# Moving the norm of each attention output behind the last row maximum of the step

## The edit

In a step that also has row maxima to take (mid), that isn't one of the last two steps and has no feed-forward batch in it, statistics, moments, variance and scaling of unit i-1's norm are issued at slot 15 and no longer at 11, 11, 12 and 13. That holds in steps 1 to 9 and 13 to 17. The residual add stays in slot 11. On the other engines nothing is moved.

```diff
+        BEHIND_MAXIMA = 15
+        def norm_behind(stage, i, lo, mid):
+            return BEHIND_MAXIMA if mid and i not in NO_PREP and ff_batch(i, lo) is None else norm_slot(stage, i)
...
                         if j == norm_slot(ADD_RESIDUAL, i) and tail:
                             add_residual(i - 1)
-                        if j == norm_slot(ADD_RESIDUAL, i) and tail:
+                        if j == norm_behind(ADD_RESIDUAL, i, lo, mid) and tail:
                             residual_stats(i - 1)
-                        if j == norm_slot(ADD_RESIDUAL, i) and tail:
+                        if j == norm_behind(ADD_RESIDUAL, i, lo, mid) and tail:
                             residual_moments(i - 1)
-                        if j == norm_slot(TAKE_VAR, i) and tail:
+                        if j == norm_behind(TAKE_VAR, i, lo, mid) and tail:
                             residual_var(i - 1)
-                        if j == norm_slot(APPLY_NORM, i) and tail:
+                        if j == norm_behind(APPLY_NORM, i, lo, mid) and tail:
                             norm_residual(i - 1)
```

## The program it belongs to

```python
scores = q @ k.T / sqrt(8)           # per batch and head, 256 x 256, with a mask
attn = softmax(scores)
a = (attn @ v) @ Wo + bo
x = (x + a - mean(x + a)) * rsqrt(var(x + a) + 1e-5)
# attentions 1 and 2 (counted from 0) also: x = x * gain + bias
```

## Where the time went without the edit

| | |
|---|---|
| time, median of 3 runs | 734.66 us (731.74 to 737.09) |
| the profiled execution | 735.88 us, span 734.2 us |
| TensorE busy | 592.7 us (81%) |
| VectorE busy | 499.0 us (68%) |
| ScalarE busy | 328.2 us (45%) |
| GpSimd busy | 199.3 us (27%) |
| chain that ended last, by engine | PE 47%; DVE 24%; issue 11%; DMA 8%; POOL 5% |
| from 50 to 235 us (185 us of steps) | PE 174.32 us busy, DVE 160.47 us, granted clock 0.97 |

### One profiled run, no edit

One profiled execution on the slowest core, in us unless ns is written; L12 is line 12 of the kernel. 1 busy time (PEld: TensorE's weight loads), 2 busy tenths in 40 slices (PEclk: granted clock), 3 DMA queues, 4 the chain that ended last, 5 costly groups with the idle time before them and its releaser, 6 DMA issues.

```text
span 734.2 us, 15188 instructions
## 1 busy us (share of the span) xinstructions
PE 592.7 (81%) x5394; PEld 416.7 (57%) x5394; DVE 499.0 (68%) x1783; ACT 328.2 (45%) x698; POOL 199.3 (27%) x249
## 2 busy tenths in 40 slices
PE   3789999999999897558999026799999996438994
PEld 2457665555555565448999013466655553227993
DVE  3756899998888847883435237767989963575434
ACT  2155665666666663203444012366666664003440
POOL 6011110122222113147560584401111001006411
PEclk9588999999999979969999657899999999556997
DMA  3544644323333045116782144423422211002311
GB/s 110 126 117 106 150 111 115 97 55 85 93 85 85 2 131 171 30 22 141 207 247 53 45 110 115 116 68 81 97 66 66 70 48 42 29 1 65 100 40 29
DMA packets 67085, 64.69 MB, mean 88 GB/s; under 512 B 8169, under 2 KB 61090, under 8 KB 64418
## 3 DMA queue, kind: packets, MB, share of 16 engines
q1 hardware_dynamic: 64082, 57.68, 29.7%
q0 software_dynamic: 2928, 6.04, 3.9%
HBM read 51.14 MB, written 12.06 MB: 86 GB/s over the span
## 4 chain that ended last, share of the span: by engine, by line
PE 47%; DVE 24%; issue 11%; DMA 8%; POOL 5%; ACT 3%; SPq 2%; DVEq 0%; POOLq 0%; ACTq 0%
PE ps L802 5%; DMA stackK<-k_parts_dram 5%; PE ps L1081 5%; PE ps L780 4%; PE ps L823 4%; DVE ps L1579 4%; PE ps L1095 3%; PE ps L809 3%; PE ps L1189 2%; POOL arena L2334 2%; PE ps L1152 2%; DVE mx L1583 2%; PE ps L1163 2%; PE ps L839 2%; PE ps L786 2%
## 5 line engine op out<-in xcount | busy, mean ns | idle before, releaser
L1327 ACT ACTIVATE arena<-ps 128x512 f32<-128x512 f32 (+1 forms) x320 | 173.7, 553 | 82.3 <-PE ps L809 70.1
L780 PE MATMUL ps<-stackK,stackQ 73*128 73x256 bf16 (+1 forms) x640 | 120.9, 275 | 20.3 <-DMA stackK<-k_parts_dram 16.6
L1583 DVE TENSOR_REDUCE mx<-ps 128x2 f32<-128x256 f32 (+1 forms) x192 | 110.1, 596 | 37.1 <-PE ps L786 30.9
L802 PE MATMUL ps<-stackQ,stackK 76*128 76x256 bf16 (+1 forms) x640 | 120.6, 271 | 5.7 <-DMA stackQ<-mT 5.7
L1579 DVE CUSTOM_DVE_ANT_0 ps<-ps,given 128x256 f32<-128x256 f32 x256 | 101.1, 452 | 4.3 <-PE ps L780 3.7
L823 PE MATMUL ps<-arena,v_aug 128*32 128x256 f32 (+1 forms) x1280 | 96.3, 374 | 1.9 <-ACT arena L1327 1.1
L780 PEld LDWEIGHTS ps<-stackK,stackQ 73*128 73x128 bf16 x640 | 64.1, 103 | 50.2 <-DMA stackK<-k_parts_dram 18.4
L802 PEld LDWEIGHTS ps<-stackQ,stackK 76*128 76x128 bf16 x640 | 52.1, 101 | 60.8 <-issue 27.2
L2308 POOL TENSOR_TENSOR rstd<-var_eps,neg_half 128x2 f32<-128x2 f32 x36 | 25.4, 705 | 202.6 <-DVE var_eps L1640 202.5
L2319 POOL DMA_INDIRECT slot_rows<-x_dram,tok x40 | 45.3, 1132 | 37.3 <-DVE tok L1877 27.0
L2257 POOL TENSOR_TENSOR q_parts<-q_rest,q_parts 128x256 bf16<-128x256 f32 x20 | 13.4, 670 | 135.5 <-ACT q_parts L1319 135.5
(11 more groups left out here) (312 smaller groups left out, 1114.8 us busy)
## 6 DMA issues: line engine op xcount, KB each, us to landing
stackQ<-q_parts_dram SPq DMA_DIRECT2D x54, 192.0 KB
stackK<-k_parts_dram SPq DMA_DIRECT2D x18, 576.0 KB
q_parts_dram<-q_parts SPq DMA_DIRECT2D x60, 64.0 KB
k_parts_dram<-k_parts SPq DMA_DIRECT2D x18, 192.0 KB, 2.1
slot_y_dram<-y_rows SPq DMA_DIRECT2D x32, 80.0 KB, 2.4
wg_b<-in_L_ffn_wg SPq DMA_DIRECT2D x8, 256.0 KB, 3.9
wu_b<-in_L_ffn_wu SPq DMA_DIRECT2D x8, 256.0 KB, 4.7
wd_b<-in_L_ffn_wd SPq DMA_DIRECT2D x8, 256.0 KB, 5.8
```

What stands on the lines that cost most here:

```text
L780: mm = pe.matmul(psM[:, at % 3, j * S:j * S + kw], stackQ[0:KEY_ROWS, buf, h, qb * P:(qb + 1) * P], stackK[0:KEY_ROWS, buf, h, 0:kw], star ...
L802: mm = pe.matmul(psE[:, at % 3, i * S + q0:(i + 1) * S], stackK[:, buf, h, kb * P:(kb + 1) * P], stackQ[0:ALL_ROWS, buf, h, q0:S], start=n ...
L1327: act.activation(probsT[:, unit % 3, i:i + 2, q0:S], psE[:, at % 3, :].rearrange("p (h q) -> p h q", h=2)[:, :, q0:S], ACT.Exp, scale=SCAL ...
L1583: mm = dve.tensor_reduce(mx[:, qb, h:h + 2], psM[:, at % 3, :].rearrange("p (h k) -> p h k", h=2)[:, :, 0:kw], AX, ALU.max, negate=True)
```

## Measured

Run time went up by 5.6%.

The changed kernel took 777.58 us (median; 768.17 to 783.7) against 734.66 us before, a ratio of 1.0561 with a 95% interval of 1.0508 to 1.0613. The ratio counts only runs that are not over 1.5% above the fastest of their kernel, so it lies a little under that of the medians. The profiled execution took 779.23 us with a span of 777.5 us. The change made the kernel slower by 41 us going by the ratio, or 43 us going by the medians.

What follows compares the result with a forecast made beforehand. Inside the steps TensorE was taken as busiest with little slack, VectorE close behind, each holding the other through three score banks. Losses of 6 + 12 us less 7 us gained made 11 us, so 745 us, range 735 to 754 us.

Steps and rivals of the forecast that it cites:

- 6 us for four steps with gain: TensorE's transposes of rows given gain and bias by GpSimd: stall, less the earlier split, about 1.5 us in four steps.
- 12 us for ten without: Other ten steps: next row maxima start about 1.5 us later against the scores, delaying score banks; taken as 1.2 us a step.
- 7 us given back: Last row maxima and split no longer behind statistics, moments and scaling: gains of 0.5 us in 14 steps.
- the first two places: VectorE idle about 0.9 us at slot 15 for GpSimd's root; TensorE stalling at transposes of normed rows, about 1.5 us.
- The way to a time that is not slower: VectorE late at most step ends: 1.3 us and slowed split return, outweighing idle 0.9 us; 731 us; within 1% 0.28, faster 0.07.
- the slowed split: Last row maxima's split on VectorE: one instruction took 0.68 us while GpSimd was at its gain; TensorE waited 0.76 us.

## Afterwards

### Why the prediction was wrong

The prediction was 745 us, made up of 6 us for four steps with gain, 12 us for ten without, and 7 us given back. Measured were 777.58 us.

The direction was right, and so were the first two places. VectorE does stand idle for GpSimd's root, 0.81 to 0.83 us in each of the 14 norms against 0.9 us forecast. TensorE does stop at the transposes of the normed rows and for the score banks.

**Main cause.** The norm now stands between the last split of one step and the first row maximum of the next. The statistics, the moments, the variance, an idle 0.8 us for the root and the scaling, one behind the other, take 2.2 us (2.6 us where the rows have no gain) in which VectorE frees no score bank and at whose end the normed rows are only just ready. TensorE wants both within about 1 us. With the scaling alone left behind the maxima, and statistics and variance back in the middle of the step, the kernel took 729.93 us against 731.19 us for the kernel before, and the whole loss was gone.

**The step that failed first: a wait was priced at its length.** TensorE's waits have a second price. After a wait of 2.26 us the granted clock fell from 1.00 to 0.50 while TensorE was at work again. In the first segment's steps about 54 us ran at half clock, against 7 us before. When TensorE was given idle matmuls to do in the places of its waits, with no other work moved, the clock stayed at 1.00 in these steps and the kernel took 755.99 us, 17 to 22 us less. The sum had no term for this. The Trainium skill's page "TensorE: Matmul & The Clock Gate", section "Terms", gives the penalty as the throttled time times the share of pulses withheld. By that page (54 - 7) x 0.5 = 24 us is an estimate for this stretch, and the 17 to 22 us measured for the whole kernel are of that size.

**The waits were sized too small.** TensorE's waits for normed rows with gain, and for the turned weights, in the kernel after (waiter, what it waited for: total us, times, longest):

```profile
PE ps L737 <- POOL XI L2290: 8.8, 4, 2.3
...
PE ps L786 <- DVE Wo L1603: 2.4, 1, 2.4
```

At the transposes of rows with gain I put 1.5 us; there were four waits of 1.96 to 2.31 us, 8.8 us in all. The row maxima before the split were already held up by TensorE's last scores (VectorE stood idle for them for 0.46 and 0.35 us in the step shown), so the split came earlier by less than the work that was moved away. For the other steps I put 1.2 us each; where the rows have no gain, one such step showed 1.05 us for the rows and 0.43 us for the first score bank. I had also taken 0.60 us for every scaling, and without gain it takes 0.99 us. With the move kept in the nine norms without gain alone the kernel lost 23 us, clock included, against 1.2 us each, 11 us, in the sum. In two of these steps I had also overlooked what VectorE copies after slot 15, the turned weights and contexts. They hold score banks too and now come behind the norm, and TensorE waited 2.4 us for each, against 0.2 and 0.7 us before. In all, TensorE's waits for normed rows, for score banks at the transposes of the outputs, and for these copies were 24 us longer than before, and its wait for the split was 4 us shorter. That leaves 20 us, near the 25 us that remained at full clock.

**The gain was counted too high.** 7 us were given back for the earlier split. TensorE's wait for the split shrank from 7.7 to 3.9 us over the whole kernel, and what it won there it lost one slot later, waiting for the rows of the same norm. 2.7 us of the 7.7 stand at the end of the first segment, where nothing was moved.

**The way to a time that is not slower that was named** was that VectorE is late at most step ends. It is so in places: before the change TensorE waited 1.66 us for the split at 538 us. It is not the rule, with 11 such waits in 20 steps, most of them well below 1 us. Its 731 us do not follow from its terms either: 1.3 - 0.9 us in 14 steps and 0.5 us for the slowed split in the five with gain give about 727 us.

### What to carry to other kernels

An in-order engine that asks another for a value should have other work between the question and the use. Moving a chain as a whole to a place where nothing follows it turns a hidden 0.8 us into idle time, whereas moving only its last link cost nothing here. Before pricing a move on an engine that feeds a ring of buffers, add up how long it frees no buffer and compare that with how far the producer can run ahead. A later reader elsewhere doesn't help: with the transposes of the normed rows two slots later in both kernels, the change still cost 6.1%. And where TensorE otherwise runs at full clock, a new wait of one or two us has to be priced at its length and at the half-clock time that may follow it: here the second part was two fifths to half of the loss.

### What the runs showed of the hardware that was not expected

The clock's fall does not follow from the length of the wait alone. In the kernel after, two steps of one kind had waits of 1.65 + 0.43 us and of 1.05 + 0.43 us at the same place, the second of each pair being for a score bank (timeline of TensorE):

```profile
577.97 0.44 PE L737 MATMUL ps<-ident,X 128*128 128x128 f32 x2 [1.65 <-DVE X L1717]
...
599.62 0.44 PE L737 MATMUL ps<-ident,X 128*128 128x128 f32 x2 [1.05 <-DVE X L1717]
```

The windows around the two, of the same kernel:

```profile
576.00:578.00 2.00, 0.35 (x4) 0.07 (x2) 1.18 (x4) 0.60 (x1) 1.39 (x2) 1.00 0.05 14
578.00:580.00 2.00, 1.56 (x12) 1.18 (x13) 2.00 (x11) 0.44 (x2) 0.00 (x0) 1.00 0.00 0
580.00:582.00 2.00, 2.00 (x20) 1.06 (x19) 1.97 (x12) 1.68 (x4) 0.00 (x0) 1.00 0.00 0
...
598.00:600.00 2.00, 0.95 (x7) 0.36 (x4) 1.43 (x5) 0.81 (x2) 1.23 (x2) 1.00 0.03 10
600.00:602.00 2.00, 1.57 (x11) 1.25 (x11) 2.00 (x12) 0.67 (x2) 0.00 (x0) 0.83 0.00 0
602.00:604.00 2.00, 2.00 (x8) 0.99 (x7) 1.62 (x8) 0.94 (x3) 0.00 (x0) 0.50 0.01 4
```

The longer wait left the clock at 1.00, and the shorter one was followed by a fall to 0.50. Shorter ones can be too: in the kernel before, waits of 0.63 and 0.31 us at 213 us were followed by a granted clock of 0.59 from 214 to 216 us. This fits the spread of the kernel after, 768.17 to 783.7 us or 2%, against 0.7% before: its two fastest runs had a mean granted clock of 0.88, its three slowest 0.84 to 0.85. No run isolated what decides whether the clock falls.
